# A closing block merged into the attention that follows it, with a context load and side jobs reordered

### What is the reference?

```
x = x + tanh(g_xattn[0]) * L0_xattn(layernorm(x), ctx, ctx)      # 16 heads of 64, then a layernorm
x = x + tanh(g_ffn[0])   * L0_ffn(layernorm(x))                  # top 2 of 8 experts
x = x + tanh(g_xattn[1]) * L1_xattn(layernorm(x), ctx, ctx, mask)
x = x + tanh(g_ffn[1])   * L1_ffn(layernorm(x))                  # top 2 of 8 experts and a shared one
# L1_xattn: q, k, v = x Wq + bq, ctx Wk + bk, ctx Wv + bv
#           softmax(q k^T / 4 - 1e9 mask) v, then Wo and bo
```

### What does the change do?

The closing block is removed. Its loads, splits, fills and mask work become the first part of the second attention's block; the transposes of the first two batches become side jobs (XC) of that block's prologue, between the keys and the queries. The gathers of the first two batches move to the end of the first expert block, on GpSimd. In the loop the load of the context 2 * pair + 4 is issued ahead of the queries' store, the side jobs XT, RB and V change steps, the split of the head outputs moves one step later, and the tail runs 13 steps in place of 8 in its second batch.

```diff
@@ side_jobs1
     if h in (2, 4):
         jobs.append(("K", after, (h // 2 - 1,)))
-    if h == 5:
-        jobs.append(("XT", older, ()))
-    if h == 6:
-        jobs.append(("RB", prev, ()))
-    if h in (7, 8, 10):
-        jobs.append(("V", nxt, ({7: 0, 8: 1, 10: 2}[h],)))
+    if h == 7:
+        jobs.append(("RB", prev, ()))
+    if h == 11:
+        jobs.append(("XT", older, ()))
+    if h in (6, 8, 10):
+        jobs.append(("V", nxt, (h // 2 - 3,)))
@@ attention1, prologue
-    prologue = [("K", 0, (c,)) for c in range(DC)] + [("Q", 0, (c, None)) for c in range(DC)]
-    prologue += [("V", 0, (k,)) for k in range(KT)] + [("K", 1, (c,)) for c in range(DC)]
-    prologue += [("XC", b, ()) for b in range(CLOSED_FIRST, CLOSE_AHEAD)]
+    prologue = [("K", 0, (c,)) for c in range(DC)] + [("XC", b, ()) for b in range(CLOSED_FIRST)]
+    prologue += [("Q", 0, (c, None)) for c in range(DC)] + [("V", 0, (k,)) for k in range(KT)]
+    prologue += [("K", 1, (c,)) for c in range(DC)] + [("XC", b, ()) for b in range(CLOSED_FIRST, CLOSE_AHEAD)]
@@ attention1, sync
                 if name == "prologue":
+                    sp.wait_ge(mask_clear, 1)
+                    sp.dma_start(mask[0][:, 0:SC], dram["mask"]).then_inc(mask_in, 16)
+                    inputs.load(sp)
+                    sp.wait_ge(mask_low, 1)
+                    for k in range(2):
+                        sp.dma_start(dram["mask_parts"][k], mask_parts[k][:].bitcast(F32)).then_inc(mask_out, 16)
                     load_context(1)
+                    store_keys(name, 0, 0)
+                    sp.wait_ge(mask_out, 32)
+                    sp.wait_ge(keys_filled, 2)
                     stack_masks(0, 0)
-                    store_keys(name, 0, 0)
+                    stack_keys(0, 0)
                     store_queries(name, 0, 0, 0)
-                    stack_keys(0, 0)
+                    sp.wait_ge(queries_filled, 4)
                     stack_queries(0, 0)
...
                 if name != "last":
                     load_context(2 * pair + 3)
                     store_keys(name, pair, 2)
+                    load_context(2 * pair + 4)
                     store_queries(name, pair, 0, pair + 1)
                     stack_masks(pair, 2)
                     stack_keys(pair, 2)
                     stack_queries(pair + 1, 0)
-                    load_context(2 * pair + 4)
                     store_keys(name, pair, 3)
@@ attention1, gpsimd
+            pool.memset(mask[0][:], 0.0).then_inc(mask_clear, 1)
+            assert inputs.mark_rows(pool, one_row, rows_marked) == MARKED
+            inputs.pad_values(pool, values_padded)
+            inputs.spread_bv(pool)
+            pool.wait_ge(mask_in, 16)
...
+            inputs.split_context_low(pool)
+            for b in range(CLOSED_FIRST):
+                closing.root(pool, b)
+            for b in range(CLOSED_FIRST, CLOSE_AHEAD + 1):
+                closing.gather(pool, b)
+            inputs.split_low(pool, "o", w_low["o"])
...
-                    if h == 9 and p is not None:
+                    if h == 10 and p is not None:
                         o_low_part(p)
@@ attention1, scalar
                 if name == "prologue":
+                    inputs.fill_queries(act, one_row, rows_marked, MARKED, queries_filled)
+                    inputs.split_context_high(act)
+                    for k in "kqv":
+                        inputs.split_high(act, k)
                     for j in plan.of(name, pair):
                         if j.kind == "V" and j.args == (0,):
+                            inputs.split_high(act, "o")
                             split_high(1, 1)
...
-                    if h == 8 and p is not None:
+                    if h == 9 and p is not None:
                         rb = plan.latest(name, pair, (local, h), "RB")
                         act.wait_ge(job_dve, plan.count(rb, "dve"))
                         act.copy(oT[0][:], o_flat[:]).then_inc(o_high, 1)
@@ attention1, vector
                 if name == "prologue":
+                    inputs.fill_keys(dve, keys_filled)
+                    inputs.split_low(dve, "k", w_low["k"])
+                    inputs.split_low(dve, "q", w_low["q"])
+                    add_new(0)
+                    inputs.split_low(dve, "v", w_low["v"])
                     for j in plan.of(name, pair):
+                        if j.kind == "XC":
+                            if j.batch + 1 < CLOSED_FIRST:
+                                add_new(j.batch + 1)
+                            closing.norm(dve, j.batch)
...
@@ experts0, gpsimd
+            pool.wait_ge(tile_map.slots_moved, 1)
+            for k in range(2):
+                pool.wait_ge(y_stored[k], 16 * (NT // 2))
+            for b in range(CLOSED_FIRST):
+                closing.gather(pool, b)
@@
-def close_layer0(nc, t, dram, closing, inputs):
...
```

More of the change, by code:

```diff
@@ L439, in __init__, with stage @@
         self.parts = {"k": self.wk, "q": self.wq, "v": self.wv, "o": self.wo}
-    def stage(self, ctx):
+    def stage(self, ctx, bank=None):
         self.raw = {k: ctx.enter_context(self.nc.sbuf_tensor(f"{self.n}raw_w{k}", list(w[0].shape), F32))
@@ L445, in stage @@
         self.bv_wide = ctx.enter_context(self.nc.sbuf_tensor(f"{self.n}bv_wide", [P, self.no, S], F32))
-        self.bv_ps = ctx.enter_context(self.nc.psum_tensor(f"{self.n}ps_bv", [P, 512], F32))
+        self.bv_ps = bank or ctx.enter_context(self.nc.psum_tensor(f"{self.n}ps_bv", [P, 512], F32))
         self.bv_spread, self.bv_through, self.bo_whole = (
@@ L453, in fill_keys, with mark_rows @@
             eng.memset(self.kx[k][:].bitcast(F32), 0.0).then_inc(done, 1)
[L455 to L459, removed]
+    def mark_rows(self, pool, one_row, own):
         pool.memset(one_row[:], 1.0).then_inc(own, 1)
-        n += 3
+        n = 1
         pool.wait_ge(own, n)
@@ L471, in mark_rows, with pad_values @@
         return n
+    def pad_values(self, pool, done):
+        for k in range(2):
+            pool.memset(self.V[k][:, :, :, DK1:QUAD], 0.0).then_inc(done, 1)
     def fill_queries(self, act, one_row, own, marked, done):
@@ L1169, in attention1 @@
     dv, n = DK1, "a1_"
-    prologue = [("K", 0, (c,)) for c in range(DC)] + [("Q", 0, (c, None)) for c in range(DC)]
-    prologue += [("V", 0, (k,)) for k in range(KT)] + [("K", 1, (c,)) for c in range(DC)]
-    prologue += [("XC", b, ()) for b in range(CLOSED_FIRST, CLOSE_AHEAD)]
+    prologue = [("K", 0, (c,)) for c in range(DC)] + [("XC", b, ()) for b in range(CLOSED_FIRST)]
+    prologue += [("Q", 0, (c, None)) for c in range(DC)] + [("V", 0, (k,)) for k in range(KT)]
+    prologue += [("K", 1, (c,)) for c in range(DC)] + [("XC", b, ()) for b in range(CLOSED_FIRST, CLOSE_AHEAD)]
+    MARKED = 5
     SCORE_BANKS, BANKS, AHEAD = 3, 2, 8
@@ L1211, in attention1 @@
         r_ps = [ps(f"ps_ring{k}") for k in range(BANKS)]
+        mask = [sb(f"mask{k}", [B, CM]) for k in range(2)]
+        mask_parts = [sb(f"mask_{k}", [B, CM], F32R) for k in ("hi", "lo")]
+        one_row = sb("one_row", [P, 2])
+        inputs.stage(ctx, s_ps[SCORE_BANKS - 1])
+        w_low = {k: sem(f"weights_low_{k}") for k in "kqvo"}
+        keys_filled, queries_filled, rows_marked, values_padded = (
+            sem("keys_filled"), sem("queries_filled"), sem("rows_marked"), sem("values_padded"))
+        mask_clear, mask_in, mask_big, mask_high, mask_low, mask_out = (
+            sem(f"mask_{k}") for k in ("clear", "loaded", "enlarged", "high", "low", "stored"))
         pads = sem("pads_written")
@@ L1258, in steps @@
                 return []
-            return [(local, h) for local in range(2) for h in range(8 if (name, local) == ("tail", 1) else H)]
+            return [(local, h) for local in range(2) for h in range(13 if (name, local) == ("tail", 1) else H)]
         def lagged(name, local, h, lag):
@@ L1385, in job @@
                     pe.wait_ge(ctx_low, b + 1)
+                if j.pair < 0 and j.kind in "KQV":
+                    pe.wait_ge(w_low[j.kind.lower()], 1)
                 if j.kind == "K":
@@ L1397, in job @@
                     c = j.args[0]
-                    if j.pair >= 0:
-                        turned_in = plan.latest(name, pair, j, "XC")
-                        pe.wait_ge(job_dve, plan.count(turned_in, "dve"))
+                    turned_in = plan.latest(name, pair, j, "XC")
+                    pe.wait_ge(job_dve, plan.count(turned_in, "dve"))
                     for d in range(DC):
@@ L1411, in job @@
                     pe.wait_ge(o_low, b + 1)
+                    if b == 0:
+                        pe.wait_ge(w_low["o"], 1)
                     for c in range(OC1):
@@ L1463, in part @@
                     job(name, pair, j)
+                    if j.kind == "V" and j.args == (KT - 1,):
+                        inputs.bv_through_wo(pe)
+                if name == "first":
+                    pe.wait_ge(inputs.bo_whole, 1)
```

(72 more changed lines are left out.)

### Where does the old version spend its time?

How to read it: one execution, slowest core, us unless ns; L and a number is a source line. 1 busy time by engine, 2 the same in 40 slices (tenths; PEclk the granted TensorE clock), 3 DMA queues, 4 the chain that set the end, 5 groups by cost and what they waited for, 6 DMA issues and landing times. The chain is left out here.

```text
span 1605.9 us, 33926 instructions
## 1 busy us (share of the span) xinstructions
PE 1408.6 (88%) x12036; PEld 1265.0 (79%) x12036; DVE 988.0 (62%) x2337; ACT 902.3 (56%) x2314; POOL 495.3 (31%) x529
## 2 busy tenths in 40 slices
PE   1899999999999999972899999368999999649998
PEld 0678888888888888862799999268888888549997
DVE  5556666666666666663344444347888887566666
ACT  3355555555555555530888888257788888432222
POOL 4112222222222222222656655523333332130000
PEclk9999999999999999985899999679999999769999
DMA  5211111110101011001867663298887876141100
GB/s 164 96 37 37 41 41 42 37 42 30 44 31 44 28 41 42 7 6 31 299 225 245 229 230 123 83 169 151 150 151 150 151 146 113 52 150 42 52 11 21
DMA packets 100331, 151.85 MB, mean 95 GB/s; under 512 B 25942, under 2 KB 86942, under 8 KB 99878
## 3 DMA queue, kind: packets, MB, share of 16 engines
q1 hardware_dynamic: 96070, 143.11, 33.7%
q0 software_dynamic: 4096, 6.57, 1.5%
HBM read 124.24 MB, written 41.91 MB: 103 GB/s over the span
## 5 line engine op out<-in xcount | busy, mean ns | idle before, releaser
L972 ACT ACTIVATE a_probs<-a_ps_scores,a_minus_max 100x361 f32<-100x361 f32 x256 | 143.9, 562 | 186.7 <-DVE a_minus_max L1035 186.7
L1035 DVE TENSOR_REDUCE a_minus_max<-a_ps_scores 100x2 f32<-100x722 f32 x128 | 116.3, 909 | 107.1 <-PE a_ps_scores L850 106.2
L1612 DVE TENSOR_REDUCE a_minus_max<-a_ps_scores 100x1 f32<-100x361 f32 x256 | 133.7, 526 | 52.9 <-PE a_ps_scores L1432 52.3
L1542 ACT ACTIVATE a_probs<-a_ps_scores,a_minus_max 100x361 f32<-100x361 f32 x256 | 147.6, 577 | 31.4 <-DVE a_minus_max L1612 31.0
L1042 DVE COPY a_probsT<-a_ps_probsT 121x600 f32<-121x600 f32 x128 | 100.2, 783 | 94.8 <-PE a_ps_probsT L859 92.7
L859 PE MATMUL a_ps_probsT<-identity,a_probs 100*121 100x100 f32 x768 | 130.9, 280 | 0.9 <-DVE a_probsT L1042 0.8
L103 PE MATMUL a_ps_ring<-a_ctxT_hi,a_wk_hi 128*128 128x362 f32 x320 | 119.7, 374 | 12.1 <-PEq L91 5.4
L859 PEld LDWEIGHTS a_ps_probsT<-identity,a_probs 100*121 100x121 f32 x768 | 106.7, 184 | 25.1 <-issue 17.4
L1441 PE MATMUL a_ps_probsT<-identity,a_probs 100*121 100x100 f32 x768 | 121.2, 266 | 0.8 <-DVE a_probsT L1618 0.5
L1441 PEld LDWEIGHTS a_ps_probsT<-identity,a_probs 100*121 100x121 f32 x768 | 117.5, 187 | 3.8 <-issue 3.3
L103 PE MATMUL a_ps_ring<-a_wv_hi,a_ctxT_hi 128*121 128x512 f32 (+1 forms) x288 | 113.4, 394 | 0.7 <-DVE a_kT_lo L1632 0.3
(11 more groups left out here) (379 smaller groups left out, 4587.3 us busy)
## 6 DMA issues: line engine op xcount, KB each, us to landing
e_w_raw<-in_moe_w_dram SPq DMA_DIRECT2D x80, 512.0 KB, 6.6
a_keys_stacked<-keys_scratch SPq DMA_DIRECT2D x96, 181.0 KB
moe_x_scratch<-in_ctxT_dram SPq DMA_DIRECT2D x16, 1008.0 KB
a_ctx_raw<-in_ctxT_dram SPq DMA_DIRECT2D x33, 361.0 KB, 6.5
e_gate<-gates_scratch SPq DMA_DIRECT2D x4, 1600.0 KB, 6.8
keys_scratch<-a_kT_hi SPq DMA_DIRECT2D x16, 362.0 KB, 8.1
keys_scratch<-a_kT_lo SPq DMA_DIRECT2D x16, 362.0 KB, 9.0
e_x_rows<-moe_x_scratch SPq DMA_DIRECT2D x20, 256.0 KB, 2.8
```

The lines of the kernel that those rows point to most:

```text
L972: act.activation(probs[h % 4][:, 0:SC], s_ps[h % 2][0:S, 0:SC], ACT.Exp, bias=minus_max[:, h % 4:h % 4 + 1], accum_out=row_sum[:, local, h ...
L1035: dve.tensor_reduce(minus_max[:, h % 4:h % 4 + 2], s_both[0:S, :, 0:SC], AX.X, ALU.max, negate=True).then_inc(neg_max, 1)
L1542: act.activation(probs[h % 4][:, 0:SC], s_ps[score_bank(local, h)][0:S, 0:SC], ACT.Exp, bias=minus_max[:, h % 4:h % 4 + 1], accum_out=row_ ...
L1612: dve.tensor_reduce(minus_max[:, h % 4:h % 4 + 1], s_ps[score_bank(local, h)][0:S, 0:SC], AX.X, ALU.max, negate=True).then_inc(neg_max, 1)
```

### How fast was the old version?

| what | us |
|---|---|
| median of three runs (1603.83 to 1608.82) | 1608.78 |
| profiled execution, its own time | 1607.64 |
| span of the profiled execution | 1605.9 |
| TensorE matmul busy, share of the span | 1408.6 (88%) |
| VectorE busy | 988.0 (62%) |
| ScalarE busy | 902.3 (56%) |
| GpSimd busy | 495.3 (31%) |

### Did it help?

The kernel now needs 1.6% less time.

| what | before | after |
|---|---|---|
| median, us | 1608.8 (1603.83 to 1609.24, 4 runs) | 1581.09 (1579.02 to 1582.72, 4 runs) |
| span of the profiled execution, us | 1605.9 | 1581.0 |
| TensorE matmul busy, us | 1408.6 (88%) | 1405.6 (89%) |
| VectorE busy, us | 988.0 | 985.1 |
| ScalarE busy, us | 902.3 | 901.9 |

The ratio of after to before is 0.984, with a 95% interval of 0.9814 to 0.9867. The kernel became 27.7 us faster, 1.9 us more than the lower end of the range allowed.

What follows compares the result with a forecast made beforehand. The prediction saw TensorE nearly idle in the passage and, in the loop, waiting on key jobs and normalized rows, ScalarE on contexts. It summed 1608.8 - 9 (passage) - 7 (loop) = 1593 us, range 1583 to 1602.

Steps and rivals of the forecast that it cites:

- the passage: From the first expert block into the second attention's first scores, TensorE nearly idle for 49.8 us; claimed -9 us in sum.
- the loop: The second attention's steady loop: 17.7 us of TensorE and ScalarE waiting removed, counted at 40%, so -7 us.
- ScalarE's wait: In the second attention's steady loop, ScalarE waits 7.8 us for contexts; the new steps and earlier load remove it.
- keys: At the second attention's start, keys start when their own inputs are there, 9 us after block start instead of 27.1: -18 us.
- the queries' chain: Two normalized batches now stand between keys and queries: about 8 us of turns between VectorE, TensorE and ScalarE.
- the barrier: Between expert block and attention: four gathers, each 1.02 busy and 0.30 of issue, make it come 5.3 us later.
- the queries' transfers: Before the first scores: keys are stacked before the queries arrive, so these no longer queue behind them, about -4 us.
- The way to slower: Step 11's turn delays step 13's output product 1.2 us in 16 batches, passage gains nothing: 1628 us; chance of slower 0.05.

### Why was the prediction right in its direction and too small in its size?

The forecast was 1593 us from 1608.8, as 9 us out of the passage and 7 us out of the loop, with 1583 us as the lower end of its range. It became 1581.09, and the split was the other way round.

The main cause is the loop. The kernel before with only the new steps of the side jobs and the earlier context load took 1584.97 us, against 1606.93 for the kernel before beside it: 22.0 of the 27.7 us. In the traces the stretch from the first to the last scores fell from 313.81 us to 297.98 with the whole change and to 295.98 with these two edits alone. Most of the remaining 4 us of the 22.0 lie in the stretches before the closing and behind the attention (3.0 and 1.1 us), which these edits do not touch and which scatter by up to 3.0 us from trace to trace.

- **The loop was counted at 40% of its waits; this step failed.** The prediction added three waits, 6.4 us of the row-inverse turn for the bank of a key job, 3.5 us of the XT turn for normalized rows, and 7.8 us of ScalarE for contexts, and kept 7 of the 17.7, since VectorE and ScalarE were well loaded and the later steps crowded. They were loaded, 85% and 81% in four steady pairs before and 88% and 85% after, but TensorE was at 92% and set the pace. Its own waits in the loop that the change ended are 6.4, 3.5 and 7.4 us (the last is in the next point), 17.3 in all (0.4 of the last stayed), and the loop became 15.8 us shorter: 91% and not 40%. With the side jobs put back to their old steps the kernel took 1593.1 us, 12.0 more; its trace has 9.8 us of the first two waits, and its loop is 9.8 us longer. Over the four steady pairs TensorE's time without a matmul fell from 12.4 to 4.8 us, and the pairs became 9.5 us shorter.
- **ScalarE's wait was not followed to TensorE.** The value products waited 7.4 us in the kernel before for turned probabilities that ScalarE copies, and the prediction did not name this wait. ScalarE was late with the copies because the context's split stands ahead of them in its instruction stream, and the split waited for the load. So the 7.8 us of ScalarE were not to be discounted for its load; nearly all came back as a wait of TensorE. With only the context load put back, ScalarE waited 14.9 us for contexts and TensorE 13.3 us for its copies; the kernel took 1594.84 us, 13.8 more, and the loop of its trace was 10.8 us longer.
- **Why the load was late.** The old place put it behind fourteen stackings from the same issuing engine. In the kernel before the seven loads of this place in the loop landed 6.5 to 9.4 us after their issue, and ScalarE waited for each; in the changed kernel they landed after 3.0 to 3.9 us and were issued 14.7 to 16.0 us ahead of their use. The Trainium skill, in "DMA: Bandwidth & Descriptors", section "Queues, rings and completion order", says that on each of the DMA engines descriptors are consumed in ring order, and the trace agrees: with the load put back, the first packet of one load moved 4.9 us after its issue, when 91% of the packets of the queries' stackings ahead of it had started; in the changed kernel the same load's first packet moved after 1.0 us.
- **Which of the steps.** With XT at step 11 and the others at their old steps the kernel took 1584.41 us, so that one move was 8.7 of the 12.0 us. Two banks go round in the order of the jobs. With the other jobs at their old steps, taking XT away from step 5 gives the row-inverse turn the bank of the key job of step 2 and not that of step 4, which VectorE was still reading; and at step 11 XT finds its normalized rows ready. In the changed kernel a value job at step 6 stands between, so the turn takes the bank of step 4 again, but at step 7, and the wait is gone too.
- **The passage: keys and the queries' chain went about as foreseen, the barrier and the queries' transfers were mis-sized.** Keys were to start 9 us after the attention's first instruction, and started after 8.60 (-18.5 us). The queries' longer chain was put at 8 us: from the first key product to the queries' store it took 14.15 us in place of 7.40, 6.8 more. The barrier was to come 5.3 us later, for four gathers of 1.32 each. It came 7.8 us later: the gathers took 5.0 us, but after the last one's end 3.04 us more passed until the first instruction of the next block. The queries' transfers were to gain 4 us, as they would no longer queue behind the keys; from the store to the first scores they took 13.45 us in place of 15.21, a gain of 1.8. The queries' stackings did land after 1.9 to 2.2 us in place of 7.9 to 8.5, but now their store had the key stackings ahead of it, and its two halves landed after 7.9 and 8.5 us in place of 2.5 and 2.3. The sum is +7.8 - 18.5 + 6.8 - 1.8 = -5.7 in place of -9, and by the medians the merged closing gave 3.9. With the gathers moved into the attention block the first instruction came 4.19 us after the expert block and the kernel took 1575.09 us, so the later barrier took 6.0 us from the passage's gain.
- **Luck.** The passage was put 3 us too high and the loop 9 us too low in the traces, so part of the second miss was made up by the first.
- **The way to slower did not occur.** It had the output product at step 13 wait for its bank behind the XT turn at step 11, in each of 16 batches. No such wait stands in the trace of after. By the kernel's own plan this could come in every second batch alone, where a query job at step 12 stands between the two; in the others the output product takes the bank of the value job at step 10. Why it does not come in those either was not tried.

### What carries over to other kernels?

Look first for the engine that sets the pace. Here TensorE was 92% busy in the steady pairs, and 91% of the waits that were taken off it came back as time. A wait of another engine counts as well when its instruction stream holds what the first needs next: follow the chain (load, split, copy, product) to the engine that sets the pace before discounting a wait. Where jobs share a few buffers in turn, look at which job's buffer each one inherits; moving one job away from its place can free the one after it. A transfer whose input is free early goes out ahead of the large ones on the same issuer; but what is put ahead of a store on that issuer delays the store, as it did with the queries here. Work in front of a barrier, such as gathers at the end of a block, holds up all engines for its length: four gathers cost 6.0 us here.

### What was not expected of the hardware?

- After the end of the last gather (1017.77 us) it took 3.04 us until the first instruction of the next block. In the trace the drain with which GpSimd ends its block lasts until 1019.80 us, 2.03 us beyond the gather's own end; the rest, about 1.0 us, is the barrier, as in the kernel with the gathers inside the attention (0.96 us from its signal to the first instruction). In that kernel and in the kernel before, the whole way from the issue of the last row store to the next block was 3.37 and 3.35 us, landing included. What the drain waits for after gathers was not tried.
- In the changed kernel the first half of the queries' store, issued at 1043.56 us behind the six key stackings of 1038.80 to 1041.47, moved its first packet at 1048.66, when 94% of the key stackings' packets had started, and the queries' stacking could go out only at 1052.52, 9.0 us after the store's issue. Before, with the store ahead of those stackings, its first packet moved 0.9 us after the issue, and the stacking went out after 4.9 us (1049.41 to 1054.27). So having the keys stacked early did not free the way for the queries; it moved the wait to their store.
- The kernels that had both the old steps and the old place of the load scattered by 10 us from run to run (1603.7 to 1614.34 over 13 runs of the kernel before, 1598.98 to 1608.79 over ten with the merged closing alone; seven other runs of the kernel before by 4.9). The kernels with the early load and all new steps scattered by 0.9 to 3.7, those with one of the two put back by 2.7 to 4.6, over four runs each. Why was not tried, and four runs can hide part of a scatter.
